# Moving a scratch region of SBUF 4,096 columns down beneath a ring of streamed weights, and the load waits that follow from it

### What is the reference?

```python
current = jnp.zeros((T,), dtype=jnp.int32)
for _ in range(DEPTH + 1):                       # DEPTH = 7
    score = jnp.einsum('td,td->t', flat_x, w1s[current]) + b1s[current]
    choice = ((jnp.sign(score) + 1.0) / 2.0).astype(jnp.int32)
    current = current * 2 + choice + 1           # node of the token on the next level
path_weights = jax.nn.gelu(jnp.abs(logits), approximate=False)
for i in range(DEPTH + 1):                       # w2s: 255 x 256 x 256, f32, 66.8 MB
    t_i = jnp.einsum('td,tdo->to', flat_x, w2s[nodes_i]) + b2s[nodes_i]
    out = out + t_i * path_weights[:, i][:, None]
```

### What does the change do?

The region `reg_q` begins at column 25,768 instead of 29,864, right behind `reg_r`, and is 4,096 columns longer; `gwT`, `xs`, `first` and `sel`, which lie behind the ring, keep their place in memory, and `onpath`, `xp` and `Pm` are laid out anew in it. The first pair that has to wait for the tree's decisions is pair 25 instead of pair 29. The wait for `colp_ready` and `s_gwT` moves from pair 37 to pair 30, and the one for `p_sort` and `p_tok` from pair 34 to pair 32.

```diff
--- before.py
+++ after.py
@@ -42,7 +42,7 @@
 NW = 10
 RING = 80
 PAIRS = RING // 2
-EARLY = 29
+EARLY = 25
 NS = 16
 HEAD = 8
 NLHS = 5
@@ -139,13 +139,13 @@
             return flat.rearrange(f"p ({' '.join(names)}) -> p {' '.join(names)}", **dict(zip(names, dims)))
 
 
-        reg = sb("reg", [128, 29864 + 14176])
-        xin = part(reg, 29864 + 12824, 128, NT, D)
+        reg = sb("reg", [128, 25768 + 18264])
+        xin = part(reg, 25768 + 12824, 128, NT, D)
 
         acc = sb("acc", [128, NT, D])
 
         vecT = sb("vecT", [128, 2, 13])
-        vec_b = part(reg, 29864 + 11800, 128, 4 * D)
+        vec_b = part(reg, 25768 + 11800, 128, 4 * D)
         gamma_b, beta_b, bout_b, gout_b = (vec_b[:, v * D:(v + 1) * D] for v in range(4))
         spare = sb("spare", [128, 1342])
         w1T = part(spare, 830, 128, 2, 256)
@@ -203,7 +203,7 @@
 
 
         reg_r = reg[:, 0:25768]
-        reg_q = reg[:, 29864:]
+        reg_q = reg[:, 25768:]
         reg_m = sb("reg_m", [128, 1280])
         reg_w = sb("reg_w", [128, 5440])
         W12 = part(reg_w, 0, 128, 2, NL, 2 * D)
@@ -226,7 +226,7 @@
         er = part(reg, 0, EP, 2 * NB, EC)
         jhot = part16(reg, 11124, EP, BF16, HR * EG, JX, 2)
         dhot = part(reg, 11124 + HR * EG * JX, EP, HR * EG * 2, WX)
-        raw = part(reg, 29864 + 5376, EP, ED, EG * 2 * DE)
+        raw = part(reg, 25768 + 5376, EP, ED, EG * 2 * DE)
         wn = part(reg_r, 17040, 128, 2, NL, D)
         wc = part(reg_r, 18576, 128, 4, NL, D)
         we = part(reg_r, 21648, DE, NL, D)
@@ -279,17 +279,17 @@
         gw = part(reg_q, 2560, 128, NT, 256)
 
         side = part16(reg_q, 5120, 128, BF16, NT, 256, 2)
-        onpath = part(reg_q, 9000, 128, NT, 256)
-
-        xp = part16(reg_q, 7080, 128, BF16, 3, NT, D)
-        Pm = part16(reg_q, 5480, 128, BF16, NT, R)
+        onpath = part(reg_q, 5720, 128, NT, 256)
+
+        xp = part16(reg_q, 7000, 128, BF16, 3, NT, D)
+        Pm = part16(reg_q, 8920, 128, BF16, NT, R)
         Gw = part(reg_w, 4420, NW - 1, LEAVES)
         cmp = part16(reg_w, 4550, NW - 1, BF16, 2, U)
         pre_i = reg_w[0:1, 4720:4720 + LEAVES].bitcast(I32)
         starts = part16(reg_q, 5160, 128, BF16, R)
-        sel = part16(reg_q, 13656, 3 * LEVELS, BF16, LEVELS, 128)
-        first = part(reg_q, 13300, 1, U)
-        gwT = part(reg_q, 11096, 128, 2, R)
+        sel = part16(reg_q, 17752, 3 * LEVELS, BF16, LEVELS, 128)
+        first = part(reg_q, 16472, 1, U)
+        gwT = part(reg_q, 15192, 128, 2, R)
         xsT = part(reg_w, 1280, 128, 2, R)
         leaf_rows = reg_w[0:3 * LEVELS, 2560:2880].bitcast(BF16)
 
@@ -301,7 +301,7 @@
         ring_flat = reg[:, 0:RING * 2 * D]
         nleaf = reg_m[:, 0:R].bitcast(I32)
         nrow = reg_w[:, 0:2 * R].bitcast(I32)
-        xs = [part(reg_q, 12376, 128, 2, R), part(consts_sb, 0, 128, 2, R)]
+        xs = [part(reg_q, 16472, 128, 2, R), part(consts_sb, 0, 128, 2, R)]
         lhs = part(reg_w, 4672, 128, NLHS, 2, WIN)
         lhs2 = part(reg_m, 640, 128, NLHS, 2, WIN)
         consts = w_root[:, 0, :]
@@ -507,11 +507,11 @@
                     e.wait_ge(g_gw, 1)
                     e.wait_ge(s_root, NT)
                 if p == EARLY + 5:
+                    e.wait_ge(colp_ready, 1)
+                    e.wait_ge(s_gwT, NT)
+                if p == EARLY + 7:
                     e.wait_ge(p_sort, 4)
                     e.wait_ge(p_tok, 1)
-                if p == EARLY + 8:
-                    e.wait_ge(colp_ready, 1)
-                    e.wait_ge(s_gwT, NT)
                 if p >= NS:
                     e.wait_ge(*loads_of(p - NS))
                 if p >= PAIRS:
```

### What does the profiler show before the change?

The page is one execution under the profiler, slowest core; times in us unless marked ns, Lnnn a source line. Parts: engine busy times, 40 slices in busy tenths (PEclk is TensorE's granted clock), DMA queues, the critical chain, the costliest instruction groups (busy, mean ns, idle before and its releaser), DMA issues. The chain is left out here.

```text
span 332.8 us, 9200 instructions
## 1 busy us (share of the span) xinstructions
PE 314.4 (94%) x2685; PEld 224.9 (68%) x2691; DVE 237.5 (71%) x689; ACT 162.1 (49%) x497; POOL 127.8 (38%) x249
## 2 busy tenths in 40 slices
PE   7998999999999999798999999999999999999970
PEld 2577869998878888484556666666666666666640
DVE  3836978983447644868989796889976766668680
ACT  2455857441153362466235565545556556555510
POOL 6400001001240122536005667575655555546565
PEclk9999999999999999979999999999999999999995
DMA  6991322846999930000855999999999999996015
GB/s 171 302 168 48 103 83 67 206 114 197 393 387 387 386 117 1 2 0 1 317 185 196 331 386 386 384 386 387 386 375 388 385 387 386 383 386 252 5 23 61
DMA packets 52612, 79.09 MB, mean 238 GB/s; under 512 B 3464, under 2 KB 20052, under 8 KB 52565
## 3 DMA queue, kind: packets, MB, share of 16 engines
q1 hardware_dynamic: 51154, 77.09, 67.1%
q0 software_dynamic: 720, 0.64, 1.7%
q10 hardware_dynamic: 690, 0.77, 0.7%
HBM read 77.21 MB, written 1.30 MB: 236 GB/s over the span
## 5 line engine op out<-in xcount | busy, mean ns | idle before, releaser
L1518 PE MATMUL ps<-reg,reg_w 128*64 (+1 forms) x688 | 154.1, 383 | 0.0
L1518 PE MATMUL ps<-reg,reg_m 128*64 128x256 f32 (+1 forms) x602 | 133.5, 380 | 0.0
L1518 PEld LDWEIGHTS ps<-reg,reg_w 128*64 128x64 f32 (+1 forms) x688 | 93.8, 138 | 50.0 <-issue 2.2
L655 POOL TENSOR_TENSOR reg_w<-reg_w 128x128 f32 x150 | 72.2, 481 | 76.3 <-ACT reg_w L922 64.1
L1518 PE MATMUL ps<-reg 125*67 125x22 f32 (+9 forms) x919 | 82.4, 245 | 1.4 <-DVE reg L1365 0.9
L1518 PEld LDWEIGHTS ps<-reg,reg_m 128*64 128x64 f32 (+1 forms) x602 | 81.3, 137 | 0.1
L1518 PEld LDWEIGHTS ps<-reg 125*67 125x67 f32 (+5 forms) x921 | 68.1, 127 | 13.8 <-issue 3.1
L921 ACT COPY reg_w<-ps 64x128 f32<-64x128 f32 x150 | 39.4, 263 | 55.4 <-PE ps L1518 55.4
L1457 DVE SCALAR_TENSOR_TENSOR reg_w<-reg_w,nid,reg 128x128 f32 x124 | 48.4, 392 | 22.1 <-PE ps L1518 18.8
L922 ACT COPY reg_w<-ps 64x128 f32<-64x128 f32 x150 | 39.2, 261 | 3.6
L1457 DVE SCALAR_TENSOR_TENSOR reg_m<-reg_w,reg 128x128 f32 x110 | 38.6, 351 | 0.2 <-issue 0.2
(11 more groups left out here) (276 smaller groups left out, 327.7 us busy)
## 6 DMA issues: line engine op xcount, KB each, us to landing
reg<-in_L_ffn_w2s_dram SPq DMA_DIRECT2D x127, 512.0 KB, 11.5
reg<-in_edge_attr_dram SPq DMA_DIRECT2D x13, 336.0 KB
reg<-in_L_gnn_Wc_dram SPq DMA_DIRECT2D x3, 512.0 KB, 5.7
reg<-in_L_gnn_Wn_dram SPq DMA_DIRECT2D x3, 256.0 KB, 4.7
out_dram<-acc SPq DMA_DIRECT2D x1, 512.0 KB
reg<-in_edge_attr_dram SPq DMA_DIRECT2D x13, 39.0 KB
reg<-in_L_mix_w_qkv_dram ACTq DMA_DIRECT2D x1, 384.0 KB, 4.8
reg<-in_x_dram ACTq DMA_DIRECT2D x2, 128.0 KB, 2.8
```

The lines of the kernel that those rows point to most:

```text
L655: e.tensor_tensor(to, to, second[:, (BASE2[l] + k) % NSEC, :], ALU.add).then_inc(added, 1)
L1518: return e.matmul(to, lhsT, rhs, start=start, stop=stop, skip_group_check=True)
```

### How long did it take before?

| what | us |
|---|---|
| median of 3 runs | 334.53 |
| lowest and highest run | 332.67, 335.25 |
| the profiled execution: its own time | 334.53 |
| the profiled execution: its span in the trace | 332.8 |
| TensorE busy in that span | 314.4 (94%) |
| VectorE busy | 237.5 (71%) |
| packets of the queue that SyncE feeds, as a share of 16 DMA engines | 67.1% |

### What did the forecast say?

TensorE bounds the end while each pair lands before its unit. The stream has 7 us more ahead of pair 40, less 5.0 of gap: 2.0 late, within 1.7 to 5 of slack, so 334.8 us, between 332.4 and 337.6.

### Faster or slower?

New time over old: 1.0088, so slower.

| | before | after |
|---|---|---|
| median, us | 334.22 (15 runs, 332.27 to 340.48) | 336.1 (15 runs, 335.48 to 342.16) |
| ratio after to before | | 1.0088, 95% interval 1.0066 to 1.0109 |
| profiled execution: time, span | 334.53, 332.8 | 337.33, 335.6 |
| TensorE busy | 314.4 | 314.8 |

A forecast was written before the change was run, and what follows sets the result against it.

The forecast's parts named there:

- Two full streams, TensorE's end counting: Last 150 us: TensorE busy 10.00 of 10 us beside transfers at 386 GB/s; only how much later the last pairs land counts.
- The gap of the full ring takes up the four pairs: Ahead of pair 40: 5.0 us of idle transfers, now filled by pairs 25 to 28, 5.4 us of transfers.
- The delay of the stream, 2.0 us: Last pairs: 7.0 us more ahead of pair 40, less the 5.0 us gap, so they come 2.0 us later.
- The slack, 1.7 to 5 us: Level 5: pair 125 lands near 302.3, its matmul begins between 304 and 307.5, so TensorE waits for nothing or some tenths.
- The strongest way to the other side: Gap ahead of pair 40 not won back: 7 us late, less slack 3.4, ends 3.6 later, 338.1 us; over 1% slower: 0.11.

### Why the time came out as it did, and where the prediction was right and wrong

The main cause: the last pairs of the weight stream land 3.0 us later (pair 125, the last of level 5: 308.56 us instead of 305.55). TensorE's own work was 0.44 us ahead in that execution, so counted against it the pair is 3.45 us late. It had 0.3 us to spare, and TensorE, which did every other unit at its old pace, loses 3.1 us between 302 and 309 us. The kernel takes 1.0088 times as long (1.0066 to 1.0109). Cutting the loads of two pairs to 32 KB each in the changed kernel, which brought pair 125's landing 3.1 us forward, took it back to 1.0009 of before (0.9984 to 1.0033). Making pair 40 of the kernel before wait for three more units, with nothing else changed, gave 1.0083 (1.0053 to 1.0114), and the same gaps in TensorE's timeline.

**Two full streams, TensorE's end counting: right.** The prediction said that transfers at 386 GB/s and a TensorE that is busy 10.00 of 10 us run side by side, and that the lateness of the last pairs is all that counts. TensorE's work is the same, 314.4 us busy before and 314.8 after, and the end moved with its gaps.

**The gap of the full ring takes up the four pairs: right.** The prediction had 5.0 us idle ahead of pair 40, which the pairs moved there fill. The trace of before has 5.3 us. (The landing of a transfer is told by sixteen increments of a semaphore; the middle one of pair 39 came at 179.50 us, that of pair 40 at 186.19, and 1.36 is the usual step.) In the kernel after, pair 40 follows pair 39 in 1.36 us. With only the first wait moved, so that pairs 25 to 28 are loaded behind the tree's decisions and the other waits stay, the kernel took 0.9993 of before; with the sort's wait at pair 30 besides, 1.0. The four pairs are free.

**The delay of the stream, 2.0 us: too small.** The prediction took the wait on the transposes to open 1.5 us behind the sort's, from a row of SyncE's waits. But SyncE began that wait only after it had issued three pairs, so the row shows what was left of it. The first pair behind the wait (34 before, 30 after) came 2.25 us later in the trace, and 2.7 counted in TensorE's own time, because that execution was 0.44 us ahead. That makes 5.4 + 2.7 - 5.3 = 2.8 us at pair 40, as the traces show; at pair 125 it is 2.7 us at the middle increment and 3.45 at the last. The wait on the transposes alone, moved from pair 37 to pair 34 in the kernel before, is free (1.0, 0.9967 to 1.0033): what costs is that it stands ahead of ten pairs in place of three to six, with the idle time already spent on the four.

**The slack, 1.7 to 5 us: this step failed.** The prediction put pair 125's landing near 302.3 us, by counting bytes back from where the transfers' mean rate fell, and its unit between 304 and 307.5. The unit started at 306.22, inside the bounds. The landing was at 305.55: 302.35 is when the middle one of the sixteen increments came, and the matmul waits for the last. With 0.36 us from landing to start, 0.3 us were left. The delay of 3.45 us less these 0.3 is the 3.1 us that TensorE lost. The row of issue and landing, 294.0 + 11.5 us, was in the profile of before and would have shown it. The end it expected, "for nothing, or for some tenths", was 3.1 us of waiting. That the 336.1 us still lie in its range of 332.4 to 337.6, and the 0.9% within its 1%, is luck: the time it gave, 334.8, stands 0.3 us above the kernel before, where 2.9 were measured, and the upper end of the range lay just high enough, 3.1 us above it.

**The strongest way to the other side.** The prediction named a gap that isn't won back, 7 us less a slack of 3.4, and 338.1 us. The gap was won back; the loss came by the slack.

**The layout: no cost seen.** With the three waits of the change on the old layout, the kernel took 1.0126 of before (1.008 to 1.0172, four runs), with the same gaps in TensorE's timeline; no cost of the new places shows beside that. In the kernel after, whose layout is new, TensorE was 0.44 us ahead before it ran into the late pairs. Two details of the layout are to be put right: the region is 4,088 columns longer (18,264 instead of 14,176), and `first` does not keep its place but moves from column 43,164 of `reg` to 42,240, where `xs` begins.

### What carries over to other kernels?

A prefetch stream can have an idle stretch in which the ring is full, and all lateness ahead of it is free until the stretch is used up; add up what the change puts into it and not the change's parts, since each part alone may measure as nothing. Then read the slack at the consumer from the landing of the very transfer it waits for (issue time plus time to landing), not from where the mean rate falls: here the rate put it 3.2 us too early, more than the whole effect. A row of waits gives only the rest of a wait that began late, so the time between two events is read from what they release.

### What did the runs show of the hardware that was not expected?

The sixteen parts of a transfer drift apart in a long stream. In the kernel before, the last increment came 0.2 us behind the middle one at pair 40, 1.5 us at pair 60, 2.8 at pair 80, 1.6 at pair 90, 2.6 at pair 100 and 3.4 at pair 120, while the middle ones kept a step of 1.35 to 1.38 us in the mean.

The last increments fall behind in jumps, and from 240 us on each jump stands shortly behind a load of instructions. In the kernel before the last increments come 0.9 to 1.0 us late from the pairs that land near 241.8, 264.3, 285.4 and 307.8 us on, and a fetch of 8 KB on the queue of instructions began at 239.3, 262.0, 283.2 and 305.9 us. In the kernel after the jumps are at 241.1, 263.6, 284.8 and 307.3 us and the fetches at 238.8, 261.5, 282.8 and 305.6. That is no proof: four other fetches of that size in the kernel before, at 246.2, 247.1, 254.4 and 291.3 us, were followed by no jump, and an earlier jump of 1.1 us, at 192.9 us, had none of that size ahead of it. The transfers of the kernel after between 303 and 306 us have that fetch and a longer one among them, as have those of the kernel before (packets, MB, share; the rows of the kernel after):

```profile
q1 hardware_dynamic: 675, 1.07, 96.6%
q8 instruction: 1, 0.02, 2.3%
q14 instruction: 1, 0.01, 0.8%
```

The last of these fetches began 5.96 us behind the small product ahead of unit 4 of level 5 in the kernel before and 6.04 us in the kernel after, so it did not move with the late stream. Before, the jump behind it hit pair 126, which nobody needed yet; in the kernel after it hit pair 124, and pair 125 behind it. The delay of pair 125 was 2.3 us at the middle increment (302.35 to 304.60) and 3.0 at the last, and its last increment would have come 0.9 us earlier without the jump at pair 124. The same happened with pair 40 held back (a jump of 1.0 us at pair 124). That a fetch holds up one of the sixteen parts is read from these coincidences and is not shown; no run took the fetches away.
